# The experts' first weights loaded in pieces of 2 KB, and the warp's gathers two under way at once

## The edit

The experts' first matrices lie in DRAM in another order: each is cut into four pieces of 512 columns of the SBUF tile, and a load writes 2 KB for each partition and piece, where one run of 8 KB for each partition was before. Each image has two semaphores for its four gathers in place of one, even and odd. The first and second gather of an image no longer wait for one another; the third waits for the first and the fourth for the second, where each waited for the one before it.

```diff
--- before.py
+++ after.py
@@ -65,6 +65,7 @@
 
 
 UNITS = NU * GT
+WPK = 512
 NLD = 16 * (13 + 4)
 VIRT = 2 * EXP
 HALVES = EXP - 1
@@ -555,7 +556,7 @@
                  "b_tp", "b_tc", "b_tl", "b_tlc", "b_ah", "b_relu", "b_ad", "b_yv", "b_pow", "b_xf", "b_ln", "b_fr", "b_x3", "b_c3p", "b_c3",
                  "b_dq", "b_dq2", "b_q1", "b_q1p", "b_q1T", "b_gu", "b_silu", "b_hb", "b_r2", "b_q2", "b_q2p", "b_q2T", "b_down", "b_x4")
         E = {n: sem("n_" + n) for n in names}
-        s_win = [sem(f"n_window{i}") for i in range(QI)]
+        s_win = [sem(f"n_window{i // 2}_{('even', 'odd')[i % 2]}") for i in range(2 * QI)]
         s_w1 = [sem(f"n_moe_w1_{i}") for i in range(3)]
         s_zero = [sem(f"n_zero{i}") for i in range(4)]
         s_out = [sem(f"n_out{i}") for i in range(2)]
@@ -585,8 +586,8 @@
 
                 if q > 1:
                     sp.wait_ge(E["t"], q - 1)
-                    for a in range(QI):
-                        sp.wait_ge(s_win[a], 16 * NG * (q - 1))
+                    for a in range(2 * QI):
+                        sp.wait_ge(s_win[a], 8 * NG * (q - 1))
                 sp.dma_start(fr[par][:, :].rearrange("p (c g) -> p c g", c=2),
                              frD.rearrange("p (c g) -> p c g", c=2)[:, :, bass.ds(q * QI * NG, QI * NG)]).then_inc(s_geo[par], 16)
                 for c in range(2):
@@ -648,7 +649,9 @@
             def moe_weight(n):
 
                 col = sp.value_load(plan[0:1, PN_W + n:PN_W + n + 1], min_val=0, max_val=(EXP - 1) * NDB * F)
-                sp.dma_start(W1[n % 3][:, :], t["moe_w1"][:, bass.ds(col, NDB * F)]).then_inc(s_w1[n % 3], 16)
+                sp.dma_start(W1[n % 3][:, :].rearrange("p (c f) -> p c f", f=WPK),
+                             t["moe_w1"][bass.ds(col, NDB * F), :].rearrange("(c p k) d -> p c (k d)", p=P, k=WPK // P)
+                             ).then_inc(s_w1[n % 3], 16)
 
             def zeros(z):
 
@@ -805,7 +808,8 @@
                     yield
                     if q == 0 and a == 0:
                         ready[:] = addresses(q, a, 0)
-                    dve.wait_ge(s_win[a], 16 * NG * (q + 1))
+                    dve.wait_ge(s_win[2 * a], 8 * NG * (q + 1))
+                    dve.wait_ge(s_win[2 * a + 1], 8 * NG * (q + 1))
                     if a % 2 == 0:
                         dve.wait_ge(E["hat"], 2 * q + a // 2 + 1)
                     for k in range(PX):
@@ -1197,14 +1201,15 @@
                         yield
                         if g_ == 0:
                             pool.wait_ge(s_idx[par], 8 * (q - par) + 16)
-                        if g_ == a * NG:
+                        k = g_ - a * NG
+                        if k == 0:
                             after(pool, E["part"], QI * (q - 1) + a + 1)
-                        else:
-                            pool.wait_ge(s_win[a], 16 * (NG * q + g_ - a * NG))
+                        elif k > 1:
+                            pool.wait_ge(s_win[2 * a + k % 2], 16 * (NG // 2 * q + k // 2))
                         gp.indirect_dma_start(
                             out=V[:, g_ * WLEN:(g_ + 1) * WLEN], out_offset=None, in_=t["windows"],
                             in_offset=bass.IndirectOffsetOnAxis(ap=idx[par][:, g_:g_ + 1], axis=0)
-                        ).then_inc(s_win[a], 16)
+                        ).then_inc(s_win[2 * a + k % 2], 16)
 
             def scatter(q):
                 par, b = q % 2, BLOCK[q]
@@ -1810,7 +1815,7 @@
         "L0_w1": blocks(a["L0_ffn_w1"].T), "L0_w2": blocks(a["L0_ffn_w2"].T),
         "L0_b1": a["L0_ffn_b1"], "L0_b2": a["L0_ffn_b2"],
         "att_W1": blocks(a["L1_cond_W1"]), "att_b1": att_b1, "att_v": att_v,
-        "moe_w1": np.concatenate([blocks(w) for w in a["L1_ffn_w1"]], 1),
+        "moe_w1": np.concatenate([blocks(w).reshape(P, -1, WPK).transpose(1, 0, 2).reshape(-1, P) for w in a["L1_ffn_w1"]], 0),
         "moe_w2": np.concatenate([blocks(w) for w in a["L1_ffn_w2"]], 1),
         "moe_b1": a["L1_ffn_b1"].reshape(EXP * NFB, P).T, "moe_b2": a["L1_ffn_b2"],
         "router": blocks(a["L1_ffn_wr"]), "router_bias": a["L1_ffn_br"],
```

## What the kernel has to compute

```python
x = x + L0_ffn(L0_cond(x, dx, angle))     # rigid warp of each image, then a ternary-weight MLP
x = x + L1_ffn(L1_cond(x))                # attention pooling, then 4 experts, top 2 of a token
x = x + L2_ffn(L2_cond(x))                # adapter chosen by an id, then a sparse filter in frequency
x = x + L3_ffn(L3_cond(x))                # matrix chosen by an id, then a gated ternary MLP

def L0_cond(X, dx, angle):                # X: 128 images of 64 x 256
    # ix, iy: rotated and shifted position of each pixel; ix0, iy0 their floors
    return gather(iy0, ix0) * (wy0 * wx0) + gather(iy0, ix0 + 1) * (wy0 * wx1) \
         + gather(iy0 + 1, ix0) * (wy1 * wx0) + gather(iy0 + 1, ix0 + 1) * (wy1 * wx1)

def L1_ffn(x):                            # w1: (4, 256, 1024), w2: (4, 1024, 256)
    h = gelu(einsum('nd,edh->enh', x, w1) + b1)
    y = einsum('enh,ehd->end', h, w2) + b2
    # the two best experts of each token, mixed by their gates
```

## Baseline

| what | before |
|---|---|
| time, median of 3 runs | 2584.3 us (2577.14 to 2584.51) |
| the profiled execution: time, span | 2576.5 us, 2574.7 us |
| TensorE (PE) busy in the span | 2089.3 us, 81% |
| VectorE (DVE), ScalarE (ACT), GpSimd (POOL) busy | 1759.0, 1570.7, 1016.1 us |
| PE busy and granted clock, 100 to 200 us | 47.59 us, 0.60 |
| PE busy and granted clock, 400 to 800 us | 334.68 us, 0.92 |
| PE busy and granted clock, 1600 to 2000 us | 350.50 us, 0.95 |
| PE busy and granted clock, 2000 to 2200 us | 188.91 us, 0.97 |
| last gather of a window issued | 1989.2 us |
| PE waits for adapters, for sorted rows | 12.8 us in 7, 10.1 us in 4 |
| DVE waits for windows (8 waits) | 24.1 us |

### Its profile

One profiled execution on the slowest core, in us unless ns is written; L12 is line 12 of the kernel. 1 busy time (PEld: TensorE's weight loads), 2 busy tenths in 40 slices (PEclk: granted clock), 3 DMA queues, 4 the chain that ended last, 5 costly groups with the idle time before them and its releaser, 6 DMA issues. The chain is left out here.

```text
span 2574.7 us, 46905 instructions
## 1 busy us (share of the span) xinstructions
PE 2089.3 (81%) x12000; PEld 1628.2 (63%) x12000; DVE 1759.0 (68%) x7891; ACT 1570.7 (61%) x2744; POOL 1016.1 (39%) x1092
## 2 busy tenths in 40 slices
PE   1344688788888888898898889999888998999965
PEld 1122466676766666676676767777766787777742
DVE  4777667676777777677787778787767554544343
ACT  1034446456666776676677677777666676666542
POOL 1445455545444544344455444444444212111110
PEclk8655699898999999999999899999989999999976
DMA  7354534344445555534555455555554445455431
GB/s 268 98 149 119 172 117 145 111 141 136 127 129 165 170 150 145 170 112 131 150 177 156 141 147 159 175 165 150 143 177 136 142 129 168 136 160 169 150 99 51
DMA packets 306117, 375.69 MB, mean 146 GB/s; under 512 B 127122, under 2 KB 251447, under 8 KB 292924
## 3 DMA queue, kind: packets, MB, share of 16 engines
q1 hardware_dynamic: 274848, 297.02, 38.6%
q0 software_dynamic: 28672, 68.21, 8.9%
q10 hardware_dynamic: 2332, 7.47, 0.7%
HBM read 291.23 MB, written 72.93 MB: 141 GB/s over the span
## 5 line engine op out<-in xcount | busy, mean ns | idle before, releaser
L1204 POOL DMA_INDIRECT w_win<-in_windows,w_idx x512 | 542.0, 1059 | 831.3 <-DMA w_win<-in_windows,w_idx 665.4
L1595 PE MATMUL bank<-moe_w,moe_hidden_T 128*128 x2528 | 640.3, 394 | 13.5 <-DVE moe_y L1037 11.5
L1579 PE MATMUL bank<-moe_xT,moe_w_tile 128*128 128x256 f32 (+1 forms) x3008 | 641.3, 358 | 8.4 <-ACT moe_xT L1364 8.3
L1579 PEld LDWEIGHTS bank<-moe_xT,moe_w_tile 128*128 128x128 f32 x3008 | 517.7, 197 | 85.2 <-ACT moe_xT L1364 14.5
L1595 PEld LDWEIGHTS bank<-moe_w,moe_hidden_T 128*128 128x128 f32 x2528 | 475.6, 197 | 88.8 <-issue 26.7
L818 DVE TENSOR_TENSOR w_prod<-w_win,w_hat 128x36 f32<-128x36 f32 x4096 | 494.3, 218 | 27.2 <-DMA w_win<-in_windows,w_idx 24.1
L1381 ACT ACTIVATE moe_hidden_T<-bank,moe_b 128x256 f32<-128x256 f32 (+1 forms) x752 | 288.8, 437 | 210.7 <-PE bank L1579 207.5
L1238 POOL DMA_INDIRECT moe_y_back<-moe_out_sorted,rows_back x128 | 129.4, 1011 | 275.9 <-DMA moe_y_back<-moe_out_sorted,rows_back 157.3
L1224 POOL DMA_INDIRECT moe_in_sorted<-c,rows x128 | 141.9, 1109 | 236.4 <-DMA moe_in_sorted<-c,rows 100.5
L1381 ACT ACT_TABLE_LOAD x129 | 165.5, 1283 | 72.9 <-PE bank L1579 70.6
L1123 DVE SCALAR_TENSOR_TENSOR hidden_back<-bank,back_stats,hidden_back 128x512 f32<-128x512 f32 x128 | 95.5, 746 | 115.9 <-ACT hidden_back L1421 115.5
(11 more groups left out here) (258 smaller groups left out, 3797.7 us busy)
## 6 DMA issues: line engine op xcount, KB each, us to landing
moe_w_tile<-in_moe_w SPq DMA_DIRECT2D x94, 1024.0 KB, 5.3
L_cond_W<-in_L_cond_W SPq DMA_DIRECT2D x128, 256.0 KB
adapters<-in_adapter SPq DMA_DIRECT2D x128, 192.5 KB
gamma_beta<-in_gamma_beta SPq DMA_DIRECT2D x128, 128.0 KB
moe_x<-moe_in_sorted SPq DMA_DIRECT2D x64, 256.0 KB
moe_out_sorted<-moe_y SPq DMA_DIRECT2D x64, 256.0 KB
x_front<-in_x SPq DMA_DIRECT2D x32, 256.0 KB
w_win<-in_windows,w_idx POOLq DMA_INDIRECT x512
```

Of the source, the lines that this page charges most:

```text
L1204: gp.indirect_dma_start(out=V[:, g_ * WLEN:(g_ + 1) * WLEN], out_offset=None, in_=t["windows"], in_offset=bass.IndirectOffsetOnAxis(ap=idx ...
L1579: last = te.matmul((H0, H1)[r % 2][:, (f % FPU) * TILE:(f % FPU) * TILE + width(n)], W1[n % 3][:, d * F + f * P:d * F + (f + 1) * P], XT[: ...
L1595: last = te.matmul(Y[:, u * D:(u + 1) * D], hT[:, (f % (2 * FPU)) * TILE + u * P:(f % (2 * FPU)) * TILE + (u + 1) * P], ap(moe2, weight + ...
```

## Expected

TensorE does most of the work but idles partly for VectorE, which waits for GpSimd's fixed order. From 2584 us it took 12 us for the start and 15 us for later waits: 2557 us, range 2530 to 2582.

## On the chip

Run time went down by 4.5%.

The changed kernel took 2464.5 us (median of 4 runs, 2453.9 to 2468.4) against 2580.7 us beside it: a ratio of 0.9552 with a 95% interval of 0.9522 to 0.9583, 116 us faster. The prediction was 2557 us, range 2530 to 2582.

What follows compares the result with a forecast made beforehand.

Steps and rivals of the forecast that it cites:

- VectorE's waits for the powers would fall by 60 us: After the start, VectorE's 268.4 us of waits for GpSimd's small powers were to fall by about 60 us.
- A quarter of that reaches the end: Much of VectorE's saved 60 us was taken as slack for TensorE; a quarter, 15 us, was counted as gain.
- The start is worth 12 us: The 27 gathers ahead of the first power were to take some 30 us less, 12 us reaching the end.
- GpSimd's waits for windows to land would fall from 665.4 to about 300 us: After the start, GpSimd's 665.4 us of waiting for gathers' landings were to fall to about 300 us.
- The 2 KB pieces count 0: The experts' weight loads, issued far ahead, could take 6 or 7 us at no cost; 0 us was counted.
- The way to slower: More packets and paired gathers delay TensorE's small loads; waits doubled and no gain give 2605 us; chance of slower 0.07.

## Looking back

### Why the prediction was wrong

The direction was right and the time was not: 27 us of gain were forecast and 116 measured.

The main cause: in the kernel before, each of an image's four gathers waited for the landing of the one before it, and the small powers that GpSimd computes for VectorE's normalizations stood behind them in GpSimd's fixed order. VectorE waited 268.4 us for them, and TensorE for VectorE: its largest wait for VectorE, for the adapter's input behind one of these powers, was 85.0 us and fell to 42.3. With two gathers under way VectorE's waits for the powers fell to 64.1 us, the time by 116 us. With the gathers' half of the change alone the kernel took 2483.0 us (ratio 0.9668), with the weights' half alone 2584.4 us (1.0039). And with the gathers left one at a time but a stand-in for the powers (a reciprocal) computed on VectorE, while GpSimd kept the same amount of work, it took 2513.9 us (0.9752): VectorE's waits for the powers removed without any faster gather give 2.5%. That they are a large cause is shown; that they are the whole of the gathers' gain is not. With two gathers under way and the stand-in on VectorE together the ratio was 0.9523, where 0.9413 would be two separate gains and 0.9668 a single one, so the gathers won something by other ways too, or the order of the work fell more luckily. A wait for something long done moved the time by 1.7%, so single shares of this size are uncertain.

- **VectorE's waits for the powers would fall by 60 us.** This is the step that failed most. They fell by 204.3. The prediction named the 80 waits of 3.4 us, set beside them a power and its scaling of about 1 us, and then took 60 us of the difference without a reason for that size. In the trace after 40 waits are left, of 1.6 us each: of the 128 powers VectorE now waits for 40 and not for 80, because GpSimd arrives early and itself waits for ScalarE's sums (121.7 us from 400 to 1900, 34.0 before). Such a wait does not shrink in step with the landings ahead of it; it disappears once the queue has slack.
- **A quarter of that reaches the end.** Too little as well, by less. In the run with the powers' stand-in on VectorE and GpSimd's work kept, VectorE's waits for powers and windows fell from 292.5 to 95.1 us, by 197.4, and the time by 63.2 (2577.1 to 2513.9): about a third, though VectorE had the powers to do as well. Two gathers under way throughout, set beside two under way for the first three groups of images alone, brought these waits from 222.7 to 59.4 us, by 163.3, and the ratio from 0.9890 to 0.9668, which is 57 us of 2576: again about a third.
- **The start is worth 12 us.** It is worth 28.5 us: with two under way for the first three groups of images alone the kernel took 2547.1 us against 2575.6, and the first expert matmul came 30.7 us earlier. The prediction took 30 us off the 27 gathers ahead of the first power and let VectorE's preparing of weights swallow more than half of it. With the whole change these gathers were issued by 100.6 us in place of 125.0, 24.4 us earlier, and nothing of that was swallowed. The 28.5 us are themselves less than what an empty wait moved a kernel by; the earlier start in the trace is what speaks for them.
- **GpSimd's waits for windows to land would fall from 665.4 to about 300 us.** They fell to 116.1 us, and in their place it waits 149.2 us for VectorE to free a buffer, where it was 60.1. The queue went from waiting for its own transfers to waiting for others.
- **TensorE's clock was not in the sum.** The same matmuls took 2065.8 us and not 2089.3. The granted clock from 400 to 800 us rose from 0.92 to 0.97 when TensorE was busy for 352.93 us of the stretch and not 334.68. That is 23.5 us of the 113.8 by which the span fell. Not all of it can be put down to filled gaps: with the gathers' half alone TensorE's idle time was as short (391.2 us against 395.1), and its matmuls took 2080.8 us, 8.5 less than before.
- **The 2 KB pieces count 0.** Alone the time was 0.4% longer (0.1 to 0.7%), small and on the slow side, and the gathers did not pass sooner: GpSimd waited 676.1 us for windows to land where it was 665.4. With the gathers the whole change stands at 0.9552 and the gathers alone at 0.9668, which would give the pieces a gain of 1.2%. In the profiled executions both differences are TensorE's matmul time and not its idle time: 9.0 us more with the pieces added to the kernel before, 15.0 us less with the pieces added to the gathers, while the idle time was 0.3 and 3.9 us longer. Whether either is theirs stays open: a wait instruction for something long done, added to the kernel with the gathers alone, moved it from 0.9668 to 0.9498. That such shifts of a few tenths of a microsecond change who meets whom in a program whose order is fixed is a guess.
- **The way to slower did not come.** It was that TensorE's waits for small loads double. TensorE's waits for adapters went from 12.8 to 7.7 us and those for sorted rows from 10.1 to 15.3, together 23 us before and after, while the first queue's packets rose from 274848 to 310944, by the 94 x 384 of the smaller pieces. The 2605 us that the prediction gave for this way should have been 2584 + 23 = 2607.

The cause of a landing's length is not in these runs, but its size fits: before the change, the shortest waits ahead of the gathers at the start were about 1.8 us after an issue of 0.94 us. The Trainium skill, in "DMA: Bandwidth & Descriptors", section "Anatomy of one DMA — SWDGE (gpsimd) path", puts a fixed part of about 2.0 us to a transfer that GpSimd issues, most of it the receipt of the write. By that figure and its rate, an estimate for the 67.6 KB of a gather is 2.0 + 0.16 us, nearly all of it latency, which a second transfer under way can cover. The trace agrees in size, and after the change pairs of gathers go out 1.24 us apart; no run here splits the 1.8 us into its parts.

Why each image got two semaphores: the Trainium skill, in "DMA: Bandwidth & Descriptors", section "Why a DMA increments its semaphore by 16 and not by 1", warns that two transfers in flight on one semaphore can let a wait pass before the first has landed. No run here shared one.

### What to carry to other kernels

Where an engine works through a fixed order, its waits for its own transfers are paid by whoever needs what stands behind them: look in the waits for a second engine that waits for small things of the first, and size the gain by those waits, which can vanish rather than shrink; about a third of what vanished reached the end here. A second transfer under way, with a semaphore of its own, can then be worth much more than the waits of the transfers' consumers show: here those waits were 24.1 us, and the gathers' half of the change won 3.3%. And before a difference of 1 to 2% between two versions of such a kernel is given to a cause, shift the timing by something that does nothing and see how far the time moves.

### What the runs showed of the hardware

- A second wait ahead of a DMA issue on GpSimd delays it. With it, a gather that waited for nothing else started 1.06 us after the piece before, and 0.30 us without. With it on 232 gathers, the kernel with two gathers under way at the start alone went from a ratio of 0.9890 to 1.0108, over 50 us, and GpSimd's idle time ahead of the gathers from 791.2 to 908.5 us. With two under way throughout, where GpSimd has slack, it cost no time (0.9668 without, 0.9498 with). That it made that kernel faster is measured and not explained.
- TensorE's granted clock mostly rose in a stretch that became fuller: 0.52 from 200 to 300 us before the change, with TensorE busy for 48.6 us of 100, against 0.69 after it with 68.6 us; and 0.92 to 0.97 from 400 to 800 us. From 100 to 200 us it did not: 0.60 with 47.6 us busy and 0.59 with 54.9.
- Loads in four times as many pieces raised the median issue on the sync engine from 343 to 383 ns. The time with them alone was 0.4% longer, less than an empty wait moved another kernel.
